# Head 0's row maxima in 512-column chunks between the Q projections of a head pair

### What is the reference?

```python
# 2048 tokens, width 1024, 16 heads of 64
qkv = xn @ w_qkv.T                       # xn = layernorm(x)
sim = q @ k.T * 64 ** -0.5               # block a: causal mask; block b: none
attn = softmax(sim, axis=-1)
out = attn @ v                           # block b: out @ w_proj.T + b_proj
x = x + out
```

### What was edited?

K is projected ahead of Q. The epilogue units of the pair before go five at a time between the K groups. After each of the four Q groups, pass A of head 0 is emitted for the four query tiles that this group has completed, no longer in the wide form but by `passA_unit`: 512-column chunks, rotating through the four banks of PB, each reduced by itself and merged by a small maximum. The projections keep A0 and A1. The bounce of head 0 is emitted ahead of the loading of the next pair's weights and of the copies of block b's weights, which stood before pass A. The helper functions move out of the loop over the pairs; apart from the new parameters of `passA_unit` they are as they were. The wide functions stay defined and are not called.

```diff
+        def passA_unit(hl, qt, ps=PA, pfx="A", rot=2):
...
+            for sc in range(nsc):
+                s0 = sc * 512
+                sn = min(512, kend - s0)
+                bank = "%s%d" % (pfx, sc % rot)
+                po = (sc % rot) * 512
+                E("pe", lambda e, qt=qt, s0=s0, sn=sn, po=po, ps=ps,
+                  Qh=Qh, Kh=Kh: e.matmul(
+                      ps[:, po:po + sn],
+                      Qh[0:64, qt * 128:(qt + 1) * 128],
+                      Kh[0:64, s0:s0 + sn],
+                      start=True, stop=True),
+                  reads=(qk, kk), writes=(bank,),
+                  inc="pe")
...
+                tc = 0 if sc == 0 else 1
+                E("dve", lambda e, sn=sn, po=po, tc=tc, ps=ps:
+                  e.tensor_reduce(
+                      tiny[:, tc:tc + 1], ps[:, po:po + sn], AXX,
+                      ALU.max),
+                  reads=(bank,), writes=("tmx%d" % tc,))
+                if sc > 0:
+                    E("dve", lambda e: e.tensor_tensor(
+                        tiny[:, 0:1], tiny[:, 0:1], tiny[:, 1:2],
+                        ALU.max),
+                      reads=("tmx0", "tmx1"), writes=("tmx0",))
...
         for c in range(NPAIR):
...
-            for s in range(2):
-                dsts = Qh_ if s == 0 else Kh_
-                wkey = "Qaug" if s == 0 else "Kaug"
+            qkv_A = [[]]
+            for s in (1, 0):
+                dsts = Kh_ if s == 1 else Qh_
+                wkey = "Kaug" if s == 1 else "Qaug"
...
-                    for _ in range(3):
-                        if ti < len(tu):
+                    if s == 1:
+                        for _ in range(5):
+                            if ti < len(tu):
+                                tu[ti]()
+                                ti += 1
+                    else:
+                        while ti < len(tu):
                             tu[ti]()
                             ti += 1
-            while ti < len(tu):
-                tu[ti]()
-                ti += 1
+                        for qt in range(4 * qn, 4 * qn + 4):
+                            passA_unit(0, qt, ps=PB, pfx="B", rot=4)
+            bounce(0)
             if c + 1 < NPAIR:
                 load_wqk(c + 1)
             if causal:
                 stage_b_chunk(c)
...
-            wide = ((PA, "A"), (PB, "B"))
-            passA_mms(0, 0, wide[0])
-            for qt in range(1, NTT):
-                passA_mms(0, qt, wide[qt % 2])
-                passA_red(0, qt - 1, wide[(qt - 1) % 2])
-            passA_red(0, NTT - 1, wide[(NTT - 1) % 2])
-            bounce(0)
             for i in range(NTT):
                 passB_unit(0, i)
                 passA_unit(1, i)
```

More of the change, by code:

```diff
@@ L588, in attn @@
         tail = [[]]
+        def passA_unit(hl, qt, ps=PA, pfx="A", rot=2):
+            Qh, Kh = Qh_[hl], Kh_[hl]
+            qk, kk = "Qaug%d" % hl, "Kaug%d" % hl
+            kend = (qt + 1) * 128 if causal else T
+            nsc = (kend + 511) // 512
+            for sc in range(nsc):
[11 more added lines that the diff above has]
+                  inc="pe")
+                if causal and sc == nsc - 1:
+                    off = po + qt * 128 - s0
+                    E("dve", lambda e, off=off, ps=ps: e.tensor_tensor(
+                        ps[:, off:off + 128], ps[:, off:off + 128],
+                        diagq[:, :], ALU.add),
+                      reads=(bank, "diagq"), writes=(bank,))
+                tc = 0 if sc == 0 else 1
[9 more added lines that the diff above has]
+                      reads=("tmx0", "tmx1"), writes=("tmx0",))
+            E("dve", lambda e, qt=qt: e.tensor_scalar(
+                stat[:, 32 + qt:33 + qt], tiny[:, 0:1], -1.0, None,
+                ALU.mult), reads=("tmx0",), writes=("mcol",))
@@ new lines, in passA_mms @@
+        def passA_mms(hl, qt, grp):
+            Qh, Kh = Qh_[hl], Kh_[hl]
+            qk, kk = "Qaug%d" % hl, "Kaug%d" % hl
+            ps, pfx = grp
+            kend = (qt + 1) * 128 if causal else T
+            nsc = (kend + 511) // 512
+            for sc in range(nsc):
+                s0 = sc * 512
+                sn = min(512, kend - s0)
+                E("pe", lambda e, qt=qt, s0=s0, sn=sn, ps=ps,
+                  Qh=Qh, Kh=Kh: e.matmul(
+                      ps[:, s0:s0 + sn],
+                      Qh[0:64, qt * 128:(qt + 1) * 128],
+                      Kh[0:64, s0:s0 + sn],
+                      start=True, stop=True),
+                  reads=(qk, kk), writes=("%s%d" % (pfx, sc),),
+                  inc="pe")
@@ new lines, in passA_red @@
+        def passA_red(hl, qt, grp):
+            ps, pfx = grp
+            kend = (qt + 1) * 128 if causal else T
+            nsc = (kend + 511) // 512
+            bks = tuple("%s%d" % (pfx, s) for s in range(nsc))
+            if causal:
+                E("dve", lambda e, q0=qt * 128, ps=ps: e.tensor_tensor(
+                    ps[:, q0:q0 + 128], ps[:, q0:q0 + 128],
+                    diagq[:, :], ALU.add),
+                  reads=(bks[-1], "diagq"), writes=(bks[-1],))
+            E("dve", lambda e, kend=kend, ps=ps: e.tensor_reduce(
+                tiny[:, 0:1], ps[:, 0:kend], AXX, ALU.max),
+              reads=bks, writes=("tmx0",))
+            E("dve", lambda e, qt=qt: e.tensor_scalar(
+                stat[:, 32 + qt:33 + qt], tiny[:, 0:1], -1.0, None,
+                ALU.mult), reads=("tmx0",), writes=("mcol",))
@@ new lines, in bounce @@
+        def bounce(hl):
+            Qh = Qh_[hl]
+            E("pe", lambda e: e.matmul(
+                PA[0:16, 0:128], stat[:, 32:48], identf[:, :],
+                start=True, stop=True),
+              reads=("mcol", "identf"), writes=("A0",))
+            E("dve", lambda e: e.tensor_copy(mT[:, :], PA[0:16, 0:128]),
+              reads=("A0",), writes=("mT",))
+            dma("pool", "gpdm", Qh[64:65, :].rearrange(
+                    "o (a b) -> o a b", a=16),
+                mT[:, :].rearrange("a b -> a () b"),
+                reads=("mT",), writes=("Qm%d" % hl,))
@@ new lines, in passB_unit, with emit_mm, emit_exp_pv @@
+        def passB_unit(hl, kt):
+            h = 2 * c + hl
+            Qh, Kh = Qh_[hl], Kh_[hl]
+            rk = ("Qaug%d" % hl, "Qm%d" % hl, "Kaug%d" % hl,
+                  "Kones%d" % hl)
+            qb0 = (kt * 128) // 512 if causal else 0
+            def emit_mm(qb):
+                po = 1024 + (qb % 2) * 512
+                E("pe", lambda e, kt=kt, qb=qb, po=po, Qh=Qh, Kh=Kh:
+                  e.matmul(
+                      PA[:, po:po + 512],
+                      Kh[0:65, kt * 128:(kt + 1) * 128],
+                      Qh[0:65, qb * 512:(qb + 1) * 512],
+                      start=True, stop=True),
+                  reads=rk, writes=("A%d" % (2 + qb % 2),), inc="pe")
+            def emit_exp_pv(qb):
+                po = 1024 + (qb % 2) * 512
+                ek = "Et%d" % qb
+                E("act", lambda e, qb=qb, po=po: e.activation(
+                    Etile[:, qb * 512:(qb + 1) * 512],
+                    PA[:, po:po + 512], AF.Exp, scale=0.125),
+                  reads=("A%d" % (2 + qb % 2),), writes=(ek,))
+                if causal and qb == qb0:
+                    ncol = ((kt % 4) + 1) * 128
+                    q0 = qb0 * 512
+                    E("pool", lambda e, kt=kt, q0=q0, ncol=ncol:
+                      e.affine_select(
+                          Etile[:, q0:q0 + ncol],
+                          Etile[:, q0:q0 + ncol],
+                          [[1, ncol]], ALU.is_ge, 0.0,
+                          base=q0 - kt * 128, channel_multiplier=-1),
+                      reads=(ek,), writes=(ek,))
+                sk = 15 if (not causal or qb == 3) else 4 * qb + 3
+                E("pe", lambda e, h=h, kt=kt, qb=qb, sk=sk: e.matmul(
+                    PB[0:65, qb * 512:(qb + 1) * 512],
+                    Vaug[:, kt * (H * 65) + h * 65:
+                         kt * (H * 65) + h * 65 + 65],
+                    Etile[:, qb * 512:(qb + 1) * 512],
+                    start=(kt == 0), stop=(kt == sk),
+                    skip_group_check=True),
+                  reads=(ek, "Vaug"), writes=("B%d" % qb,), inc="pe")
+            prev = None
+            for qb in range(qb0, 4):
+                emit_mm(qb)
+                if prev is not None:
+                    emit_exp_pv(prev)
+                prev = qb
+            if prev is not None:
+                emit_exp_pv(prev)
@@ new lines, in epilogue_units, with ev, tr @@
+        def epilogue_units(hl, use_pa):
+            h = 2 * c + hl
+            units = []
+            def ev():
+                E("act", lambda e: e.activation(OTsb[0:65, :],
+                                                PB[0:65, :], AF.Copy),
+                  reads=BB4, writes=("OTsb",))
+            units.append(ev)
+            def tr(tt):
+                slot = (tt % 8) * 128 if use_pa else tt * 128
```

(73 more changed lines are left out.)

### What does the profiler show before the change?

One profiled execution on the slowest core, in us unless ns is written; L12 is line 12 of the kernel. 1 busy time (PEld: TensorE's weight loads), 2 busy tenths in 40 slices (PEclk: granted clock), 3 DMA queues, 4 the chain that ended last, 5 costly groups with the idle time before them and its releaser, 6 DMA issues.

```text
span 7817.1 us, 61561 instructions; the slowest of 8 cores (7786.9 to 7817.1 us)
## 1 busy us (share of the span) xinstructions
PE 4897.2 (63%) x15758; PEld 1576.5 (20%) x15942; DVE 2808.9 (36%) x5501; ACT 1779.8 (23%) x2880; POOL 421.9 (5%) x633
## 2 busy tenths in 40 slices
PE   0223666666665766666557777778777757665664
PEld 0111111111111322222121111111111123222221
DVE  2445333333333423333134433432432434223331
ACT  0323222222222211111022233233233212111110
POOL 0100000000000100010000000000000001000100
PEclk9656555555555887887675555555555578778887
DMA  8860000000000644454300000000000006444543
GB/s 232 292 216 0 9 9 9 9 9 9 9 6 4 204 148 143 143 180 130 94 6 1 3 3 1 3 3 0 3 3 1 1 14 205 145 145 132 173 151 126
DMA packets 260108, 580.51 MB, mean 74 GB/s; under 512 B 78204, under 2 KB 94844, under 8 KB 259068
## 3 DMA queue, kind: packets, MB, share of 16 engines
q0 software_dynamic: 101520, 400.71, 16.4%
q1 hardware_dynamic: 137388, 150.69, 6.8%
q10 hardware_dynamic: 20864, 25.17, 0.9%
HBM read 542.80 MB, written 48.23 MB: 76 GB/s over the span
## 4 chain that ended last, share of the span: by engine, by line
PE 43%; DVE 17%; DMA 16%; ACT 11%; issue 9%; POOL 2%; another core or an unknown queue 1%; DVEq 1%; ACTq 0%; SPq 0%; POOLq 0%; PEldq 0%
PE PB L748 9%; DMA Wdsl<-wd_tT 8%; PE PA L723 7%; ACT Etile L733 7%; DVE tiny L693 6%; PE PB L922 5%; PE PA L910 4%; PE PA L639 4%; PE PA L599 4%; DMA Wusl<-wu_tT 3%; PE PA L1028 3%; DVE t2T L1014 2%; DVE tiny L653 2%; PE PB L1028 2%; PE PA L558 2%
## 5 line engine op out<-in xcount | busy, mean ns | idle before, releaser
L733 ACT ACTIVATE Etile<-PA 128x512 bf16<-128x512 f32 x1664 | 945.1, 596 | 2443.1 <-PE PA L723 2442.8
L748 PE MATMUL PB<-Etile,Vaug 128*65 128x512 bf16 x1664 | 1009.0, 614 | 506.1 <-POOL Etile L741 294.1
L723 PE MATMUL PA<-Qaug,Kaug 65*128 65x512 bf16 x1664 | 949.7, 626 | 89.2 <-DMA Qaug<-mT 89.2
L653 DVE TENSOR_REDUCE tiny<-PA 128x1 f32<-128x512 f32 (+2 forms) x832 | 531.5, 658 | 724.4 <-PE PA L639 662.8
L1028 PE MATMUL PA<-Wdsl,t2T 128*128 128x512 bf16 x992 | 368.9, 457 | 421.1 <-DMA Wdsl<-wd_tT 393.9
L748 PEld LDWEIGHTS PB<-Etile,Vaug 128*65 128x65 bf16 x1664 | 222.9, 134 | 1522.5 <-issue 1522.0
L910 PE MATMUL PA<-Wgsl,actT 128*128 128x512 bf16 x2024 | 513.9, 397 | 4.8 <-issue 2.2
L922 PE MATMUL PB<-Wusl,actT 128*128 128x512 bf16 x1990 | 491.9, 387 | 23.1 <-DMA Wusl<-wu_tT 18.7
L639 PE MATMUL PA<-Kaug,Qaug 64*128 64x512 bf16 (+2 forms) x832 | 434.4, 577 | 102.5 <-DVE tiny L653 99.9
L496 PE MATMUL PA<-ident,stg 128*128 128x128 bf16 x512 | 64.8, 307 | 580.5 <-ACT stg L486 350.9
L1042 DVE SCALAR_TENSOR_TENSOR X<-PA,tiny,X 128x1024 f32<-128x1024 f32 x16 | 20.5, 1284 | 1061.4 <-PE PA L1028 1061.4
(11 more groups left out here) (124 smaller groups left out, 4443.1 us busy)
## 6 DMA issues: line engine op xcount, KB each, us to landing
Wdsl<-wd_tT SPq DMA_DIRECT2D x512, 256.0 KB, 2.6
Wgsl<-wg_tT POOLq DMA_DIRECT2D x128, 1024.0 KB, 7.2
Wusl<-wu_tT POOLq DMA_DIRECT2D x128, 1024.0 KB, 8.1
wch<-wg POOLq DMA_DIRECT2D x16, 2048.0 KB, 19.6
wch<-wu POOLq DMA_DIRECT2D x16, 2048.0 KB, 15.9
wch<-wd POOLq DMA_DIRECT2D x16, 2048.0 KB, 17.1
X<-x POOLq DMA_DIRECT2D x1, 8192.0 KB, 31.3
wg_tT<-wstg ACTq DMA_DIRECT2D x8, 1024.0 KB, 12.3
```

Source lines behind the costliest of these rows:

```text
L653: E("dve", lambda e, sn=sn, po=po, tc=tc: e.tensor_reduce(tiny[:, tc:tc + 1], PA[:, po:po + sn], AXX, ALU.max), reads=(bank,), writes=("tm ...
L723: e.matmul(PA[:, po:po + 512], Kh[0:65, kt * 128:(kt + 1) * 128], Qh[0:65, qb * 512:(qb + 1) * 512], start=True, stop=True),
L733: E("act", lambda e, qb=qb, po=po: e.activation(Etile[:, qb * 512:(qb + 1) * 512], PA[:, po:po + 512], AF.Exp, scale=0.125), reads=("A%d" ...
L748: E("pe", lambda e, h=h, kt=kt, qb=qb, sk=sk: e.matmul(PB[0:65, qb * 512:(qb + 1) * 512], Vaug[:, kt * (H * 65) + h * 65: kt * (H * 65) + ...
```

### How fast was the old version?

| | |
|---|---|
| time before, median of 3 runs | 7822.94 us (7816.83 to 7824.55) |
| profiled execution: its time, span | 7818.65 us, 7817.1 us |
| PE busy | 4897.2 us, 63% |
| VectorE (DVE) busy | 2808.9 us, 36% |
| ScalarE (ACT) busy | 1779.8 us, 23% |
| chain that ended last, by engine | PE 43%, DVE 17%, DMA 16%, ACT 11%, issue 9% |
| wide reductions (L693, both PSUM tensors) | 256, median 2.2 to 2.3 us |
| chunk reductions of head 1 (L653) | 832, 531.5 us busy, mean 658 ns |

### What did the forecast say?

PE was taken to pace the projections and DVE (VectorE) the row maxima; 21.5 us an unmasked and 9.5 us a masked pair, eight of each, add 248 us to 7823: 8070 us, 7985 to 8130 in eight cases of ten.

### Faster or slower?

Change in run time: +4.2%.

The changed kernel takes 8153.21 us (median of 8 runs, 8139.33 to 8158.17), against 7823.74 us for the kernel before (median of 8, 7808.02 to 7834.33): a ratio of 1.042, with a 95% interval of 1.0409 to 1.0431. It is slower, as forecast, but by 329 us where 248 us were forecast, and the time lies 23 us above the stated range (7985 to 8130).

The account below looks back on a forecast made before the run.

Parts of the forecast that it names:

- reducing head 0's scores in 512-column chunks with a merging maximum behind each: Head 0's row maxima: a four-chunk tile takes 4.22 us against 2.72, adding 24.0 us a pair unmasked, 12.0 masked.
- The strongest case against the forecast: Head 0's row maxima: narrow form takes no longer than wide, only the hiding stays, 7735 us; faster given 0.04.
- Hiding three Q groups a pair: Last three Q groups, issued while DVE still has banks to reduce, leave the path: 3 x 1.82 = 5.5 us a pair.
- VectorE's wait at each Q group: Three boundaries a pair: some 4.7 us of PE work against 3.6 us backlog, about 1 us new wait each, 3 us.
- The epilogue tiles are packed tighter into the K groups, but their chain stays as long.: Epilogue tiles among the K groups: tighter packing leaves their chain as long, with no time added to the sum.
- the unmasked forecast of 21.5 us a pair: Pairs without the mask, eight of them: 24.0 - 5.5 + 3 = 21.5 us more a pair.
- the masked one of 9.5 us: Pairs with the mask, eight of them: 12.0 - 5.5 + 3 = 9.5 us more a pair.

### Why the direction was right and the size was not

**The main cause, forecast rightly: reducing head 0's scores in 512-column chunks with a merging maximum behind each.** VectorE sets the end of that stretch, and a tile of four chunks takes 4.23 us where one wide reduction took 2.72 us. With the chunks put alone into the kernel before, behind all projections, it took 8129.09 us (ratio 1.0387), 304 us more, beside 329 us for the whole change; in the traces the maxima stretch (from head 0's first score matmul to the bounce, the matmul that transposes the negated maxima) grew by 110 us in the masked (causal) and 187 us in the unmasked block, 298 us. The forecast took 1.50 us more for a four-chunk tile from head 1's existing chunked form and had 12 + 24 us a pair, 288 us. The 10 us above it have another cause than the chunks: the first four masked tiles, of one chunk in either form, took 5.74 us in place of 4.52 us, since each tile starts in the same bank; with the bank counted on from tile to tile they took 4.47 us.

**Most of the price is the merging maxima and the waits on them, and not the number of reductions.** When the chunk maxima went to columns of their own and one small reduction merged them, a tile took 2.95 us and the kernel with the chunks alone 7902.54 us, 227 us less. The strongest case against the forecast was that the small instructions would run back to back, so that chunks cost no more than the wide form. They did not as the kernel stands. With the dependence gone the unmasked stretch takes 385 us against 362 us; the masked one still takes 302 us against 250 us, and the kernel is 77 us slower than before. The Trainium skill, "VectorE: DVE Perf Modes", section "Rules for kernel authors", says of chained operations to minimize their count and not the semaphores. By that rule only the two missing instructions of a tile would have counted, an estimated 0.5 us (0.26 us each); the traces show 1.28 us, so here it accounts for less than half.

**Hiding three Q groups a pair, forecast at 88 us, worth 79 us.** With the order changed and the wide form kept behind the projections, the stretch of a pair ahead of the first score matmul summed to 537.0 us over the 16 pairs; in the changed kernel it is 458.3 us. The last three groups ran at 1.9 us each there, near the 1.82 us of the forecast. The mechanism and nearly the size were right; the 79 us are a difference of two traces, as no run hid the groups behind the wide form.

**The term that was mis-sized: VectorE's wait at each Q group.** It stands where a projection group of 512 tokens of Q (a Q group) comes between two sets of row maxima. The forecast had it in all pairs at about 1 us each, 48 us in all: 4.7 us for a projection group, an eviction and a matmul, against a backlog of three reductions, 3.6 us. Without interleaving the maxima stretches took 909.3 us, with it 980.8 us: 71.5 us, 58 of them in the masked block, where 24 were forecast. The backlog was what failed. There the first four tiles have one chunk and the next four two, and every tile starts in the first bank, so PE can be one or two chunks ahead and no more. At the first boundary of one pair VectorE had 1.5 us of work left for 5.2 us of waiting, and idled 3.69 us, at the second 2.77 us. With the bank counted on from tile to tile the kernel took 8101.01 us and those waits were 0.17 and 0.72 us. In the unmasked block, four chunks to a tile, the wait was smaller than forecast (13.5 against 24 us).

**The step that failed: "The epilogue tiles are packed tighter into the K groups, but their chain stays as long."** These tiles are the transposes and scalings of the output of the pair before, which fill the gaps between projection groups. The forecast put this term at nothing. The chain does not stay as long. Transposes that share a bank follow each other only through VectorE, 1.0 us apart, and the only ones that cost nothing are those whose predecessor was finished during a projection group. Four groups cover fewer than six. With K first, five units to a group and the wide form kept, the kernel took 7868.50 us (ratio 1.0056); with three of these units to a group, spread as before, 7829.42 us (0.9996, same as before). That is 43 us where the forecast had none. About 28 us of it are the chain: a core ran 198 transposes directly behind another in place of 170. The rest is the clock: projection groups, the fourth of a pair above all (3.50 us in place of 2.13 in the masked block), ran at 1.2 GHz that had mostly run at 2.4, 18 us in all.

**The sum.** Measured in the traces: chunks 298 (the same bank for every tile included), packing 45, hidden groups -79, waits at the boundaries 71.5, together 335 us. Forecast: 288, 0, -88, 48, together 248 us. Half of the 87 us between them is the packing, a quarter the boundaries, the rest the two others. Split between the pairs, the unmasked forecast of 21.5 us a pair met 22.1 (176.8 us over eight), and the masked one of 9.5 us met 19.8 (158.1 us). How much of the boundary waits is the low clock stays open in part: the Q groups between the maxima ran at the low clock in every pair of the changed kernel, and no run held the clock fixed. Of the 63 us that the running bank took off the masked stretches at most 13.5 us can be clock, since only the second Q group of a pair ran faster with it (1.90 in place of 3.59 us).

### What carries over to other kernels?

Overlap that hides a few microseconds on one engine is lost at once if it forces the engine that sets the pace into a form with more instructions that wait for each other; price the new form first, from a place where the kernel already runs it, and see whether its partial results can be made independent. The lead that a rotation of buffers gives is counted in what is really in flight at that point: a rotation that restarts for every tile gives a one-chunk tile no lead at all. Small dependent work between big blocks is paid by the number of blocks that cover it, so moving the same units behind fewer blocks is not free.

### What did the runs show of the hardware?

- Four 512-column reductions out of PSUM that do not depend on each other took 2.48 us, 0.60 us apart, although one alone shows 0.69 us: VectorE starts the next before the last has ended. A dependent pair of reduction and one-element maximum took 1.12 us, with 0.10 us ahead of the maximum and 0.17 us behind it.
- How busy PE was does not tell its clock here. In pass B (the exp and the product with V) of the unmasked block before the change it was busy 98.98 of 120 us at a granted clock of 0.50 (1.2 GHz); of the projection groups of a pair the first ones ran at 3.41 us, and behind transposes and their waits the later ones at 1.82 us (2.4 GHz). Among the chunked maxima the Q groups of the changed kernel stayed at the low clock (3.6 us, median). The Trainium skill, "TensorE: Matmul & The Clock Gate", section "Part 1: The HAM clock gate", says that activity releases the throttle; these traces do not agree for a load on all eight cores. The opposite rule fails as well: PE was busy 20.78 of 32 us at 0.80 over the projections of one pair before the change, and a little less, 19.45 of 33 us, at 0.51 over those ahead of the maxima in one pair of the changed kernel.
- Small changes of the order beside a projection group moved its clock. With five units in place of three (a transpose and its scaling each) behind the groups ahead of it, the fourth masked group went from 2.13 to 3.50 us on average; with the running bank, the second masked Q group went from 3.59 to 1.90 us in all 64 pairs of the eight cores.
